# Layer normalisation of the token tiles moved from VectorE to ScalarE, in a two-layer transformer kernel with hand-written engine orders

## The chip, the core and the metric

The kernel runs on one core of a Trainium2 chip. The metric is the device time of one execution, in microseconds. The time before is the median of three runs.

## The reference, cut to what matters

```python
x = L0_attn_X                                   # 4 sequences, 512 tokens, 128 features, float32
xn = layernorm(x)                               # (x - mean) * (var + 1e-5) ** -0.5, no gain, no shift
x = x + causal_attention(xn, Wq, Wk, Wv) + window_transformer(xn, ...)
xn = layernorm(x)
x = x + multi_query_attention(xn, proj_q, proj_k, proj_v, proj_o) + gated_ffn(xn, w_gate, w_up, w_down)
```

The causal attention has one head. The window transformer has two layers, each with 8 heads of width 64, l2-normalised and rotated queries and keys, windows of 64 tokens, and a GELU-gated feed-forward block with a layer normalisation of its own. The multi-query attention has 8 heads with 128-wide keys over all 512 tokens. All matrices are float32; the kernel splits each operand into a high part in fp32r and a low part (the rest), and multiplies high by high, low by high and high by low.

## The kernel before, in words

Everything stays on the core: x sits in `x_tok` (tokens in partitions), its transposed copy in `xresT` (features in partitions). The work is cut into items. An item has a kind and an index, and each engine has a list of the items that it takes part in, in the order in which it issues them. The five lists are strings, `ORDER`, with one letter an item: the n-th occurrence of a letter is the n-th item of its kind. Every engine works its own list strictly in order and waits on semaphores for the items of the others, so whatever stands behind a waiting item waits too. A sixth string, `BANKS`, names the PSUM bank (seven in a ring) of each item of TensorE that needs one. Both strings come from a planner and are not computed in the kernel.

The letters that matter here:
- `T` (aST): statistics of one sequence's tokens. VectorE computes four `bn_stats`, four `bn_aggr` and variance + 1e-5 (L843 to L848); POOL raises it to the power -0.5 into `xrstd` (L559).
- `N` (aLN): VectorE forms (x - mean) * rstd for four 128x128 tiles into `tokbuf` (L857), TensorE transposes them (L1092), ScalarE copies the result into `xresT` (L657) and its high part into `xh` (L660). It occurs 8 times: c = 0 to 3 for the first normalisation of the four sequences, 4 to 7 for the second.
- `L` (aXL): VectorE's low part `xl` (L872). `K`, `Q`, `V`: projections of attention. `S`: scores, then VectorE's row maximum (L927). `E`: ScalarE's exponential (L705). `I`: reciprocal (VectorE, L934) and scaling of the weights (POOL, L602). `R`: transposes of the weights (TensorE, L1152), high part (ScalarE, L737) and low part (VectorE, L944). `O`: weights by values, then `OH` and `OL` (L748, L951). `P`: the output projection.
- `q`, `n`, `a`, `t`: queries and keys of one unit (4 heads of one sequence and layer; there are 16 units, 4 items each): TensorE's projection, ScalarE's square (L765), VectorE's sum and rotation (L992, L1003, L1010), POOL's addition (`q`, L564), POOL's chain of 12 small linked instructions for the inverse norm (`n`, L571 to L582), POOL's scaling of `rot` (`a`, L590), TensorE's transposes (`t`, L1250). `s`, `e`, `i`, `r`, `v`, `w`: scores, exponential, scaling (POOL, L596), transposes (L1281), weights by values (L1298) and output projection of the window attention.
- `W` (aW): one of 12 parts of the window transformer's weights, split on ScalarE (L637) and on VectorE or POOL (L548). `B` (aTB): POOL's rotary tables (L541).
- `F`, `Y`: the result back into token order and out.

`tokbuf` is one buffer: `tok_before` names the item of TensorE that must have read it before it is written again. Where a semaphore is waited for between two small instructions of one engine, the code calls that a link. The first normalisation feeds everything, the window transformer and the causal attention are interleaved up to about 360 us, and what follows is mostly multi-query attention.

Of the kernel before, what the change touches and what calls it, by code (L numbers as in the profile page):

```python
# [57 lines left out]
def f32(ap):  # L58
# [19 lines left out]
    "T": ("aST", [(c,) for c in range(2 * B)]), "N": ("aLN", [(c,) for c in range(2 * B)]),  # L78
# [50 lines left out]
    "SP": (
        "pppppppJpHppppJpJJJpppFFFF"),  # L130
# [4 lines left out]
    "0123456023104306302024102412461326401230451064256034520135423054105231453604536425042362301436516402"  # L135
    "5643065430623505213254025342651030143610416234150460231253421354036104510365243120546416042136023614"
    "3042105604145345042301536210536213064356236135021025340523014653136413243106324652035061542643256412"
    "5361234635012142302460432054362453021632456035143025143012510461354252635240625463064520456150354031"
# [116 lines left out]
def build(nc, io):  # L255
# [15 lines left out]
    n_xn = plan.count("DVE", {"aLN"})  # L271
# [42 lines left out]
    with ExitStack() as ctx:  # L314
        def sb(name, shape, dt=F32):
            return ctx.enter_context(nc.sbuf_tensor(name, shape, dt))
# [43 lines left out]
        xvar, xrstd = sb("xvar", [P, NI]), sb("xrstd", [P, 2, NI])  # L360
# [97 lines left out]
        with nc.Block() as block:  # L458
# [66 lines left out]
            def _(pool_engine):  # L525
# [8 lines left out]
                for item in POOLS:  # L534
# [89 lines left out]
            def _(act_engine):  # L624
                act = Waits(act_engine)
                for item in ACTS:
# [16 lines left out]
                    elif kind == "aLW":  # L643
# [783 lines left out]
```

## Time and profile before

| | |
|---|---|
| median of three runs | 722.52 us (722.27 to 722.86) |
| the profiled execution, its own time | 723.11 us |
| its span in the profile | 721.1 us |
| busy time: TensorE, VectorE, ScalarE, POOL | 676.5, 581.3, 533.3, 499.5 us |
| TensorE's mean granted clock | 0.982 of full speed |

Times in the rows are microseconds from the start of the span. PE is TensorE's matmuls, PEld its weight loads, DVE VectorE, ACT ScalarE, POOL GpSimd. A timeline row is: start, duration, engine, line, operation, out<-in, shapes, count merged into the row, and in brackets how long the engine had been idle before it and whose end released it. Matmuls are pipelined, so that a busy TensorE is not one at its peak.

### The profile page before, as it was taken

The numbers are of one execution on the slowest core, as the hardware profiler recorded it, in microseconds if no ns is written. First come the engines' busy times: TensorE is split into PE (matmuls) and PEld (weight loads), VectorE is DVE, ScalarE is ACT, GpSimd is POOL, SyncE is SP. The second block draws the span as 40 slices with busy tenths as digits, with TensorE's granted clock in tenths as the row PEclk, the third lists the DMA queues.
The fourth block names the chain that finished last, engine by engine and source line by source line (L and its number), as shares of the span: only waits on it lengthen the run. The fifth ranks groups of instructions, "written<-read, shape, count | busy, mean of one in ns | idle before, by whom it ended". The sixth has DMA issues, their size and how long they took to land.

```text
span 721.1 us, 15524 instructions
## 1 busy us (share of the span) xinstructions
PE 676.5 (94%) x5458; PEld 547.5 (76%) x5458; DVE 581.3 (81%) x1297; ACT 533.3 (74%) x1482; POOL 499.5 (69%) x618
## 2 busy tenths in 40 slices
PE   5677999999898999989999999999999999999996
PEld 3456878687676777757788887888888888888884
DVE  5987889788787888879797788899687878878763
ACT  5656897988988889896987676676766667667662
POOL 4997888999989989998868374464454454543451
PEclk9788999999999999999999999999999999999999
DMA  7300010000100000210100000000000000000000
GB/s 216 111 24 1 3 44 2 25 23 24 34 24 1 25 23 24 70 42 3 44 1 2 23 1 1 1 1 16 1 0 1 16 1 1 0 1 16 1 0 15
DMA packets 14988, 15.59 MB, mean 22 GB/s; under 512 B 1728, under 2 KB 12736, under 8 KB 14912
## 3 DMA queue, kind: packets, MB, share of 16 engines
q1 hardware_dynamic: 14912, 14.61, 7.2%
q8 instruction: 44, 0.72, 0.4%
q14 instruction: 32, 0.26, 0.1%
HBM read 7.26 MB, written 1.05 MB: 12 GB/s over the span
## 4 chain that ended last, share of the span: by engine, by line
PE 64%; DVE 6%; ACT 4%; POOL 4%; issue 2%; DVEq 0%; ACTq 0%; POOLq 0%
PE bank L219 15%; PE bank L220 14%; PE bank L221 14%; PE bank L1152 8%; PE bank L1298 3%; PE bank L1272 2%; PE bank L1281 2%; PE y_ps L219 1%; PE bank L1250 1%; PE y_ps L221 1%; PE y_ps L220 1%; ACT weights L712 1%; DVE rot_b L1010 1%; POOL weights L596 1%; DVE sumsq L992 1%
## 5 line engine op out<-in xcount | busy, mean ns | idle before, releaser
L602 POOL TENSOR_TENSOR weights<-weights,inv 128x512 f32<-128x512 f32 (+3 forms) x144 | 143.7, 1006 | 116.1 <-DVE inv L934 115.8
L705 ACT ACTIVATE weights<-bank,negmax 128x512 f32<-128x512 f32 (+3 forms) x144 | 98.4, 683 | 27.0 <-DVE negmax L927 8.1
L927 DVE TENSOR_REDUCE negmax<-bank 128x1 f32<-128x512 f32 (+3 forms) x144 | 94.9, 660 | 15.9 <-PE bank L221 12.5
L944 DVE TENSOR_TENSOR WL<-bank,WH 128x512 fp32r<-128x512 f32 (+3 forms) x144 | 94.0, 656 | 11.8 <-ACT WH L737 7.4
L712 ACT ACTIVATE weights<-bank,wnegmax 128x128 f32<-128x128 f32 x256 | 91.9, 389 | 12.8 <-DVE wnegmax L1017 3.1
L737 ACT CAST WH<-bank 128x512 fp32r<-128x512 f32 (+3 forms) x144 | 82.0, 577 | 23.5 <-PE bank L1152 23.3
L564 POOL TENSOR_TENSOR rot<-rot,rot_b 128x512 f32<-128x512 f32 x64 | 82.8, 1293 | 12.8 <-DVE rot_b L1010 12.6
L1152 PE MATMUL bank<-ident,weights 128*128 128x128 f32 x552 | 84.2, 273 | 1.5 <-DVE rot_b L1010 1.1
L1152 PEld LDWEIGHTS bank<-ident,weights 128*128 128x128 f32 x552 | 67.7, 140 | 18.4 <-DVE rot_b L1010 1.4
L596 POOL TENSOR_TENSOR weights<-weights,winv 128x512 f32<-128x512 f32 x64 | 67.4, 1055 | 6.6 <-DVE winv L1025 6.6
L620 POOL TENSOR_TENSOR HL<-gl,HH 128x512 fp32r<-128x512 f32 (+1 forms) x36 | 46.8, 1300 | 33.4 <-DVE gl L979 33.2
L590 POOL TENSOR_TENSOR rot<-rot,norm_inv 128x512 f32<-128x512 f32 x64 | 68.1, 1065 | 0.0
L219 PE MATMUL bank<-WH,VH 128*128 128x512 f32 (+1 forms) x176 | 62.8, 357 | 0.3 <-DVE WL L944 0.3
L220 PE MATMUL bank<-WL,VH 128*128 128x512 f32 (+1 forms) x176 | 62.0, 353 | 0.0
L221 PE MATMUL bank<-WH,VL 128*128 128x512 f32 (+1 forms) x176 | 62.0, 352 | 0.0
L219 PE MATMUL bank<-KH,QH 128*128 128x512 f32 x128 | 58.5, 457 | 0.1
L712 ACT ACTIVATION_READ_ACCUMULATOR weights<-bank,wnegmax 128x1 f32 x256 | 58.1, 227 | 0.0
L219 PE MATMUL bank<-w_h,hh 128*128 128x256 f32 (+1 forms) x128 | 52.1, 407 | 4.5 <-ACT weights L705 1.8
L992 DVE TENSOR_REDUCE sumsq<-sq 128x8 f32<-128x512 f32 x64 | 43.3, 677 | 13.7 <-ACT sq L765 9.6
L748 ACT CAST OH<-bank 128x512 fp32r<-128x512 f32 x26 | 15.3, 587 | 48.6 <-PE bank L221 48.6
L221 PE MATMUL bank<-KH,QL 128*128 128x512 f32 x128 | 50.6, 395 | 0.0
L220 PE MATMUL bank<-KL,QH 128*128 128x512 f32 x128 | 50.5, 395 | 0.0
(187 smaller groups left out, 1975.6 us busy)
## 6 DMA issues: line engine op xcount, KB each, us to landing
V<-V SPq DMA_DIRECT2D x32, 192.0 KB, 2.9
V<-l_w_all_in SPq DMA_DIRECT2D x6, 259.5 KB, 3.1
gl<-l_w_all_in SPq DMA_DIRECT2D x6, 259.5 KB, 3.1
x_tok<-l_x_in SPq DMA_DIRECT2D x4, 256.0 KB, 5.9
out_dram<-x_tok SPq DMA_DIRECT2D x4, 256.0 KB, 2.3
KT<-l_rotary_in SPq DMA_DIRECT2D x1, 512.0 KB, 4.2
tables<-l_w_all_in SPq DMA_DIRECT2D x1, 512.0 KB, 3.5
tables<-l_w_all_in SPq DMA_DIRECT2D x1, 448.0 KB, 3.3
```

The lines of the kernel that those rows point to most:

```text
L219: nc.tensor.matmul(out, lh, rh, start=start, stop=False)
L220: nc.tensor.matmul(out, lh, rl, start=False, stop=False)
L221: return nc.tensor.matmul(out, ll, rh, start=False, stop=stop)
L564: nc.gpsimd.tensor_tensor(rot[:, i, :], rot[:, i, :], rot_b[:, i % 2, :], ALU.add)\
L596: nc.gpsimd.tensor_tensor(w, w, k, ALU.mult).then_inc(wweights_ready, 1)
L602: nc.gpsimd.tensor_tensor(w, w, inv[:, T % 8:T % 8 + 1].to_broadcast([P, n]), ALU.mult)\
L705: nc.scalar.activation(weights[:, k, 0:n], ps[:, 0:n], ACT.Exp, bias=negmax[:, T % 8:T % 8 + 1], accum_out=rowsum[:, T % 8:T % 8 + 1]).the ...
L712: last = nc.scalar.activation(weights[:, k, c * P:(c + 1) * P], ps[:, c * P:(c + 1) * P], ACT.Exp, bias=wnegmax[:, T % 8, c:c + 1], accum_ ...
L737: nc.scalar.copy(dst, ps[:, 0:n * P].rearrange("p (k q) -> p k q", q=P)).then_inc(act_used, 1)
L927: nc.vector.tensor_reduce(negmax[:, T % 8:T % 8 + 1], bank[:, ring.bank(item), 0:n], AX_X, ALU.max, negate=True).then_inc(max_ready, 1)
L944: nc.vector.tensor_tensor(low, ps[:, 0:n * P].rearrange("p (k q) -> p k q", q=P), f32(high), ALU.subtract).then_inc(dve_used, 1)
L1152: last = nc.tensor.transpose(ps[:, k * P:(k + 1) * P], weights[:, slot_of[item], k * P:(k + 1) * P], ident[:])
```

## The change

ScalarE gets a new kind of item, `z` (aXN), eight of them. It writes the four tiles of `tokbuf` as Identity activations with a scale and a bias for each partition: x * rstd + (-mean * rstd). POOL's part of `T` forms the bias (`xshift`): it multiplies the means by -1, takes the power as before, and multiplies both, linked. VectorE's `N` is gone. All lists and the bank string are laid out anew; apart from `z` on ScalarE and the missing `N` on VectorE each list has the same letters as before, in another order.

```diff
@@ CODES
+    "z": ("aXN", [(c,) for c in range(2 * B)]),
@@ POOL, aST
+                        pool.wait_ge(x_stats, 2 * NI * n_x[item])
+                        link(nc.gpsimd.tensor_scalar(xshift[:, c % 2, :], xmv[:, c % 2, :, 0], -1.0, None, ALU.mult))
                         pool.wait_ge(x_var, n_x[item])
-                        nc.gpsimd.tensor_tensor(xrstd[:, c % 2, :], xvar[:], minus_half[:], ALU.pow)\
+                        link(nc.gpsimd.tensor_tensor(xrstd[:, c % 2, :], xvar[:], minus_half[:], ALU.pow))
+                        nc.gpsimd.tensor_tensor(xshift[:, c % 2, :], xshift[:, c % 2, :], xrstd[:, c % 2, :], ALU.mult)\
                             .then_inc(x_rstd, 1)
@@ ScalarE
+                    elif kind == "aXN":
+                        c = item[1]
+                        b = c % B
+                        act.wait_ge(x_rstd, n_xpow[("aST", c)])
+                        old = tok_before[("aLN", c)]
+                        if old is not None:
+                            act.wait_ge(bank_filled, ring.filled(old))
+                        for i in range(NI):
+                            last = nc.scalar.activation(tokbuf[:, i * P:(i + 1) * P], x_tok[:, b * NI + i, :], ACT.Identity,
+                                                        bias=xshift[:, c % 2, i:i + 1], scale=xrstd[:, c % 2, i:i + 1])
+                        last.then_inc(xn_ready, 1)
@@ VectorE
-                    elif kind == "aLN":
-                        c = item[1]
-                        b = c % B
-                        dve.wait_ge(x_rstd, n_xpow[("aST", c)])
-                        old = tok_before[item]
-                        if old is not None:
-                            dve.wait_ge(bank_filled, ring.filled(old))
-                        for i in range(NI):
-                            last = nc.vector.tensor_scalar(tokbuf[:, i * P:(i + 1) * P], x_tok[:, b * NI + i, :],
-                                                           xmv[:, c % 2, i, 0:1], xrstd[:, c % 2, i:i + 1],
-                                                           ALU.subtract, ALU.mult)
-                        last.then_inc(xn_ready, 1)
@@ ORDER, the first line of each list and the end of TensorE's
 "PE":
-        "NVQKqsqSqSqSSppppNRKQRSSNtqKQtRqtsqtRqsNrOsRZRVSstqrtSqrtSRqvtrqSQRsKsvOpRVZtSqrtsqRtrqStqRssrpswrvS"
+        "NVQKqqsqSqSSSppNRpKQpRSSNtqKQtqtqRtsRqsORVZRSsNtqrtSqrtsRqtSqrvRsSQrKOsvZtpqrtrqsRtStRsSqwqpRrsVsvrs"
...
-        "UQOGRVPRSRFRSOSRSPQRDSRSRSUSDQODRSPRSRSRSOQRSPRSRSRSOQRSPRSRSRSORSRPRSORSRSPRORRPOPF"
+        "RSRSRQURSORSRSPRSDORSRQPRSDSRSORSRQPRSGSRSORSRQPRSUSRSSQORSRSPRSRSRDRORSRSPRSORRRPOPF"
 "ACT":
-        "WWNhVWQKMWqWWEqEWEWpWqWpNqRWEhKWQRENtqKpQptREqtqtRehqNerOReRVEtqetrqERtErqvtrqQREKevOpRetVqrtEqRtreq"
+        "zWWNhVWQKMWMWqWqEEWzqEWpNRWqWpKWQEWRzhENtqKQpptqtERqtRhqeORVzRENetqetrqERtrqterqRvEQreKeOvtpqrtrEqRtt"
 "DVE":
-        "TCNWWLhQKVWSqSTSqSINqITRLqIKIhQRNSTSILqKQRIqssqRiNhqiLsZRsSiRVIqSiSqRIIqvSqRsKsQiIvRZiSVqsIsqSRiqRsi"
+        "TCWWLhQKVWqSTSqSITqLRSIqKQITSRSIhILqKQqIRqRshqRVZRSsisIsLiqSiqRISqiqsRvSsQiIKiZvqIqSRsSsRIiwqiRqsVsv"
 "POOL":
-        "TBBWWWqTWqWIWqIWTnWaqWaIaqaITqIIqinqaiaiaIaqiqIIqnqaiaiaIaqIqiqinqaiaiaIaqIqiqinqamaiaiaqbiqiqiinqad"
+        "TBBWWWqTWqIWTqWInWaWqWaqaIaIqITIqnqaiaiaIaqiqIqinqaiaiaIaqIqIiqinqaiaiaIaqiqiqInmaqiaiaiaqibqqnqaiad"
```

The waits of TensorE's `N` and of VectorE's `aOT` for `tokbuf` now count the items of ScalarE.

## Rows read from the trace of the kernel before

**Rows 1.** Windows: stretch, length, busy us (instructions) by engine, PEclk, DMA share, GB/s.
```profile
0.00:18.00 18.00, 9.18 (x34) 7.09 (x34) 10.37 (x26) 10.02 (x18) 8.59 (x19) 1.00 0.70 217
18.00:36.00 18.00, 11.38 (x49) 8.53 (x48) 17.27 (x49) 11.69 (x27) 16.81 (x20) 0.72 0.38 111
36.00:60.00 24.00, 15.06 (x97) 11.74 (x98) 21.40 (x49) 13.46 (x39) 19.42 (x25) 0.78 0.07 18
60.00:360.00 300.00, 286.28 (x3085) 225.39 (x3085) 248.99 (x561) 258.34 (x823) 273.27 (x377) 0.99 0.09 25
360.00:700.00 340.00, 339.97 (x2129) 283.90 (x2127) 275.30 (x602) 232.68 (x565) 177.23 (x176) 1.00 0.02 5
700.00:721.10 21.10, 14.60 (x72) 10.90 (x70) 7.93 (x15) 7.12 (x15) 4.12 (x4) 0.95 0.04 13
```

The engines stand in the order PE, PEld, DVE, ACT, POOL.

**Rows 2.** Timeline of TensorE, its largest gaps between 18 and 360 us.
```profile
28.15 0.63 PE L1092 MATMUL bank<-ident,tokbuf 128*128 128x128 f32 x4 [1.37 <-DVE tokbuf L857]
...
32.48 0.76 PE L219 MATMUL bank<-xh,wqk_h 128*128 128x512 f32 x1 [2.09 <-DVE xl L872]
...
41.62 1.09 PE L1250 MATMUL bank<-ident,rot 128*128 128x128 f32 x4 [1.65 <-POOL rot L590]
...
57.72 1.08 PE L1092 MATMUL bank<-ident,tokbuf 128*128 128x128 f32 x4 [4.67 <-DVE tokbuf L857]
...
230.96 0.63 PE L1250 MATMUL bank<-ident,rot 128*128 128x128 f32 x4 [1.82 <-POOL rot L590]
```

**Rows 3.** Timeline of VectorE, the normalisations between 18 and 60 us.
```profile
24.69 3.31 DVE L857 TENSOR_SCALAR tokbuf<-x_tok,xmv,xrstd 128x128 f32<-128x128 f32 x4
...
38.01 1.11 DVE L857 TENSOR_SCALAR tokbuf<-x_tok,xmv,xrstd 128x128 f32<-128x128 f32 x4
...
55.24 2.33 DVE L857 TENSOR_SCALAR tokbuf<-x_tok,xmv,xrstd 128x128 f32<-128x128 f32 x4
```

**Rows 4.** Timeline of POOL, its waits between 18 and 60 us and the next instruction.
```profile
29.93 1.27 POOL L564 TENSOR_TENSOR rot<-rot,rot_b 128x512 f32<-128x512 f32 x1 [0.77 <-DVE rot_b L1010]
...
51.67 1.28 POOL L564 TENSOR_TENSOR rot<-rot,rot_b 128x512 f32<-128x512 f32 x1 [0.44 <-DVE rot_b L1010]
...
54.72 1.26 POOL L564 TENSOR_TENSOR rot<-rot,rot_b 128x512 f32<-128x512 f32 x1 [0.83 <-DVE rot_b L1010]
...
59.68 0.29 POOL L571 TENSOR_SCALAR sumsq<-sumsq 128x32 f32<-128x32 f32 x1 [2.70 <-DVE sumsq L992]
60.05 0.22 POOL L572 TENSOR_SCALAR norm_inv<-sumsq 128x32 int32<-128x32 int32 x1
```

**Rows 5.** Timeline of POOL and of TensorE, one `rot` tile near 88 us.
```profile
86.06 1.04 POOL L590 TENSOR_TENSOR rot<-rot,norm_inv 128x512 f32<-128x512 f32 x1
...
88.33 0.60 PE L1250 MATMUL bank<-ident,rot 128*128 128x128 f32 x4
```

**Rows 6.** Groups by line and shape: busy us, mean ns | idle before, releasers.
```profile
L712 ACT ACTIVATE weights<-bank,wnegmax 128x128 f32<-128x128 f32 x256 | 91.9, 389 | 12.8 <-DVE wnegmax L1017 3.1 <-PE bank L1281 2.7 <-issue 1.9
...
L1281 PE MATMUL bank<-ident,weights 128*128 128x128 f32 x256 | 40.0, 279 | 1.6 <-POOL weights L596 0.8 <-ACT weights L712 0.3 <-DVE gl L979 0.3
...
L1298 PE MATMUL bank<-wT,V 128*64 128x64 f32 x1024 | 36.9, 225 | 0.9 <-ACT weights L712 0.5 <-DVE rot_b L1010 0.3
...
L559 POOL TENSOR_TENSOR xrstd<-xvar,minus_half 128x4 f32<-128x4 f32 x8 | 8.3, 1035 | 7.1 <-DVE xvar L848 7.0
...
L737 ACT CAST WH<-bank 128x128 fp32r<-128x128 f32 x4 | 1.1, 272 | 1.1 <-PE bank L1152 1.0
```

**Rows 7.** Timeline, the first tile's normalisation and POOL's first table.
```profile
6.39 1.12 DVE L857 TENSOR_SCALAR tokbuf<-x_tok,xmv,xrstd 128x128 f32<-128x128 f32 x4 [0.44 <-POOL xrstd L559]
...
11.43 6.76 POOL L541 TENSOR_TENSOR tables<-KT,h_tok 128x256 f32<-128x256 f32 x8 [5.08 <-DMA cols<-l_cols_in]
```

**Rows 8.** Timeline of TensorE, two waits after 708 us.
```profile
709.64 0.50 PE L219 MATMUL y_ps<-OH,w_h 128*128 128x512 f32 x1 [0.60 <-DVE OL L951]
710.92 0.47 PE L219 MATMUL bank<-WH,VH 128*128 128x512 f32 x1 [0.31 <-DVE WL L944]
```

More of the change, by code:

```diff
@@ L77 @@
     "d": ("wA", [(k, c) for k in range(S) for c in range(3)]),
-    "T": ("aST", [(c,) for c in range(2 * B)]), "N": ("aLN", [(c,) for c in range(2 * B)]),
+    "T": ("aST", [(c,) for c in range(2 * B)]), "z": ("aXN", [(c,) for c in range(2 * B)]), "N": ("aLN", [(c,) for c in range(2 * B)]),
     "L": ("aXL", [(c,) for c in range(2 * B)]), "K": ("aK", [(c,) for c in range(2 * B)]),
@@ new lines @@
+        "vpptwqrtrqtRqtSqrsOrsRlsvsvsVZtbqrptpqrtrqtsqgrgsgsdsddwtvqrvSptrqtpqtrqsrswfvlRvspstpqrwbrtSqtrtqrq"
+        "svgsgsgvdpdtqdrtpqtrqtsqsrwfvrlrsRsvspptqwbrtrqtvqtsqgrgsgsdsddvtpqrtpqrtsqstrqwrvlrsfvsSptbqtpqtrqt"
+        "qrwgrgvgsvsRsddOdtpqrtpqrtsqtrqfsrZwsvslsvpptqwbrtqrstsqtrqvrsgvgdgdsdptqrtrqtrqtqswsvsflrpXsvrtpqpw"
+        "brNrtvqQrVtQqtgqgsgsKsvddStdttpwRtSrpSrlSRfORrSPrbSRSsRsgOsRgPRgvOrsrSQPvdQdrRSdwSOrRvPSfRSvORwPRSlS"
+        "OGSURbPSQRQGXSDORSRPSRSUQORSGPSRORDRPROSOPSUQSRPSNDRgRgdgdOdRSKSXSQSfPRSRSRSRQORSRSPRSGSORQRSPRVRSUS"
@@ new lines @@
+        "ORSRQRSGSURSNSRFPQORSRDPRSORSRSPQSDRSGRSORSRQPRSUSRSKSORQRSPRSRSDSORQRSPRSRSGSORQRSPRSRSUSORQRSPRVRF"
+        "SGORSRSPQSDRSURSORSRQPRSDSRSORSRQPRSGSRSORSRQPRSUSRSXSQORSRSPRSRSDRSORSRSPRNROQRQPRKGUOSVSPSGSFRSRQS"
+        "RSRSRQURSORSRSPRSDORSRQPRSDSRSORSRQPRSGSRSORSRQPRSUSRSSQORSRSPRSRSDRORSRSPRSORRRPOPF"),
+    "ACT": (
+        "zWWNhVWQKWMWqWqEEWzqEWpNRWqWpKWQEWRzhENtqKQpptqtERqtRhqeORVzRENetqetrqERtrqterqRvEQreKeOvtpqrtrEqRtt"
+        "REeqepRrqEVvreevphtpqrtreqRteqtrEqOrReveveVtbqrteqtrprpqtqregggeetvqrevtrqtpEtqrprqeevhRvptpeqrertqt"
+        "rtbqrEvqegggvetpqertptqtreqreqhvreRrvpeptqebrqtrvtqtqregggevetqrteqtrppqetrqervreevhtqtbppqtrtEqrrqv"
+        "gggRveeeOtpqrtpeqrtrtqJqrhevJeevpptqJbtqretrqtJrvqreevegggJtqrtreqtrtpqqveerepvrteqzbrNrtvqpQrpVtQqt"
+        "qgggKveeEttpteREtrErpReOERrErbEREReOeRRgggOvreEvQrerRQEEOrRvERvEORREOEGRbEQREQGEORzREREEQORGEREORRRO"
+        "EOEQRENERRgggOREKEQEERREREREQORzERERGEOERQRREVREEORRERQGEREYNERQEORREREORREEQERGEREORREQREREKEOERQRR"
+        "EREEOERQRREREGEOERQRREREEOERQRYREVRGEORREEQEREREORREQREREEORREQRGEREEORREQREREEQOERREzEREREROERRERER"
+        "NOQRQRKGOVEYEGEREREQRERERQEREORREREEORREQREREEORREQRGEREEORREQREREQEOERREREREERORREREEORRROY"),
@@ new lines @@
+    "DVE": (
+        "TCWWLhQVKWqSTSqSITqLRSIqKQITSRSIhILqKQqIRqRshqRVZRSsisIsLiqSiqRISqiqsRvSsQiIKiZvqIqSRsSsRIiwqiRqsVsv"
+        "IsisivhwqiqRSiqIqRsmsivskvisZViqiqqssqisdsddwiivqSivqIqssqwfiivmRvhsksiwqiSqqsvqisIssddvidqiqsisqwif"
+        "qmvhsvisRkiqwiqvqssqisdsddviiqiqssqiwqmvsisfikSvihqqIqwqvsssRvsdididiqiqqfsqwsiZvsmishvikqwJqsisqvqs"
+        "isividddJqiqqwsqvissfmsiXiTvkiqwLvqQVQqqssssKvdSidIidwSiRISmISRkfiOISRISSIRsIRsiOiRRssOvSiIvQdidSRwI"
+        "SdIOQRvSIfRSvIORwRSmISOkGISURSIQRIXSTIGOQRSSRISUIRIOQSRGISRIORRROSIOSUISQRISLIRRddSdISOSRISIQKfXSIRS"
+        "RISIRTIRQOSRSIRSIRSIGOIRSRQRIVSUISRIOSRRISRQSIGRSIUFISRQILOSRRIRSIOSRSIRSIQISRGSIRIOSRRIQSUISRSIRSIK"
+        "OIRSRQSIRSIRSIOIRSRQSIRSIRSIGOIRSRQSIRSIRSIUOIRSRQRIVSRFGIOSRSIRSIQISRUISRIOSRRIQSRSIRSIIOSRRIQSRSIG"
+        "SIRIOSRRIQSUISRSIRSIXQTOISRSIRSSIRISRIROSIRSRIRIRLOQRQRKGUOSVSISISFIGSIRRISRSIQSIRUISRQIROSRSIRSIRIO"
+        "SRRIQSRSIRSIIOSRRIQSRSIGSIRIOSRRIQSUISRSIRSQIOSIRSRISIRSIRIROSRSIRSIRIORRROF"),
@@ new lines @@
+    "POOL": (
+        "TBBWWWqTWqIWTqWInWaWqWaqaIaIqITIqnqaiaiaIaqiqIqinqaiaiaIaqIqIiqinqaiaiaIaqiqiqInmaqiaiaiaqibqqnqaiad"
+        "aiaqidiqdqInqamiaiaiaqiqbqniaqadaiadqidqiIqinmaqiaiaqaibqqnqaiadiaiaqdqiqidnmaqaiaiaqibqIqnqaaaaidid"
+        "iqdiqJqnJamqiaiaqaiqibJqnqaiaiaiaqidqddqniamqTiaiqaiabqqnqaaadaIididIimIiIIbIIiiiIdidIdIIImIIbUIITII"
+        "UIIIIIUIIIdddIIIIIITIIIIIIUIIIIIUIIIIIIIIIIUIIIIIIIIIIIIIIIUIIIIIIUIIIIIIIIIIIUIIITIIIIIIIIUIIIIIIIU"
+        "IIIIIIIIIIIIIIUIIIIIIIIIII"),
@@ L129 @@
     "SP": (
-        "pppppppJpHppppJpJJJpppFFFF"),
+        "pppppppJpHppppJJpJJpppFFFF"),
 }
 BANKS = (
[L135 to L138, printed above, removed]
@@ new lines @@
+    "5213025315031260543256132064251635126523032150623645025621536213453643125316430256432542501256142142"
+    "6045103241434623165234154260213605142664506341506341506436250456415634635253164015602140531264142361"
+    "2314536512643542051462501625431630456015240360346503456105301501234160231430430153054215632503425423"
+    "1641364136532415634251645604365035460243562406132456013246510435021450364015230415302146530214653021"
+    "5643520146301245630145236014253601425360145230614251032610425361042536104523610453621053462105436215"
@@ L147 @@
+    "3041265304126530412653041265301246530124536012453612045361204365120436510243651024365102436510243651"
+    "0243651024365102436105243601524361025436102546310254631025460312543061250413625041362504136250413625"
+    "0413625041623504612350461235046123")
 class Plan:
@@ L270, in build @@
     n_xpow = plan.count("POOL", {"aST"})
-    n_xn = plan.count("DVE", {"aLN"})
+    n_xn = plan.count("ACT", {"aXN"})
     n_xl = plan.count("DVE", {"aXL"})
@@ L1088, in _ @@
                         c = item[1]
-                        pe.wait_ge(xn_ready, n_xn[item])
+                        pe.wait_ge(xn_ready, n_xn[("aXN", c)])
                         for i in range(NI):
```

37 lines of the change are left out of this document (3 added, 34 removed).

## The prediction, made before the changed kernel ran

> **What bounds the kernel now.** I read the windows first. TensorE is busy for 339.97 of the 340 us from 360 to 700, and for 286.28 of the 300 us from 60 to 360; in the first 60 us it is busy for 9.18 + 11.38 + 15.06 = 35.6, and in the last 21.1 for 14.60 [rows 1]. So 24.4 us of its idle time lie in the first 60, 13.7 in the 300 behind them, none in the long last stage, and 6.5 at the end. TensorE's work is the same in both kernels (its list has the same 884 items, in another order), and the last stage takes up no slack: each microsecond by which TensorE's list gets ahead before 360 us is a microsecond of the total. The question is what holds it back before that.
>
> The second view is TensorE's gaps in the first 60 us. The largest stand on the normalised tokens: 1.37 us before the transposes of sequence 1, 4.67 before those of sequence 3, and 2.09 before K of sequence 1, which needs the same tokens a step later; 1.65 more stand on POOL's `rot` [rows 2]. The third is VectorE's timeline: four identical 128x128 instructions of L857 take 1.11 us at 38.01, where POOL runs small instructions, but 3.31 at 24.69 and 2.33 at 55.24, where it runs long ones back to back [rows 3]. They read and write SBUF alone. The Trainium skill ("SBUF — State Buffer", section "SBUF: two separate sides") says that VectorE in a two-port mode and GpSimd take a shared port pair as an exclusive lock for a whole instruction, and that ScalarE has ports of its own; the trace agrees with the first half, with its 3.31 against 1.11.
>
> The fourth view is POOL. From 11 to 360 us it is nearly full (16.81 of 18 and 19.42 of 24 in the start, 273.27 of 300 behind it) [rows 1], and of its few gaps before 60 us the four that count wait for VectorE: 0.77, 0.44, 0.83 and 2.70, together 4.74 us [rows 4]. TensorE follows POOL closely: the `rot` tile that POOL scales at 86.06 is done at 87.10, and its transposes run at 88.33 [rows 5], 1.2 us behind.
>
> **The change, part by part.** The prices are in [rows 6] unless another group is named.
>
> VectorE loses the eight groups of L857: 32 instructions. Three groups lie between 18 and 60 us and hold it for 3.31 + 1.11 + 2.33 = 6.75 us [rows 3].
>
> ScalarE gains 32 activations 128x128. None is in this trace with a scale and a bias from SBUF; the nearest are a plain cast of that size at 0.272 us and an exponential with a bias at 0.389. I take 0.33 each, 1.3 us a tile (bounds 1.1 and 1.6). ScalarE is busy for 11.69 of 18 and 13.46 of 24 us in the start [rows 1], so it has the room; in the last stage it is busy for 232.68 of 340. The Trainium skill ("ScalarE: Activation LUTs", section "Rules for kernel authors") speaks against the move: add and multiply belong on VectorE, and an activation costs about 0.3 us plus 0.83 ns per element; an estimate from it is 0.41 us each, 1.6 a tile, the upper bound above, and the sum would move by 0.3 us on the first tile alone.
>
> POOL gains two small instructions a tile. The nearest are the linked ones of the norm, 0.29 and 0.22 us on 128x32, with 0.08 between them [rows 4]; the upper bound is the power, 1.035. Two with their links are 0.65 us a tile (bounds 0.5 and 2.1). The negated mean can run before the variance is there, but POOL is full, so it counts.
>
> First tile: the power, a link, a multiply and ScalarE in place of VectorE make the tokens 0.33 (one linked instruction) + 0.2 us later than at 6.39 + 1.12 [rows 7]. That is hidden, since POOL, which sets the pace, does not start on its tables before their DMA is in, at 11.43 [rows 7]; if it weren't, it would cost 0.5.
>
> The new lists. I counted the letters ahead of the points where TensorE takes a tile from POOL. Ahead of the last `t` of the second unit POOL had 43 items and has 42 (one `i` less, 1.04 us by the like-sized instruction in [rows 5]); TensorE has one `S`, one `r` and one `v` less behind it, about 0.3 + 40.0/64 + 36.9/32 = 2.1 us [rows 6]. So the sum there is:
> - POOL's four waits for VectorE go, since VectorE has 6.75 us less to do: -4.74. (What is late next is POOL itself.)
> - three tiles' small instructions, +1.95, and one item less, -1.04: POOL is 3.83 us earlier.
> - TensorE has 2.1 us less done at that moment: its list is ahead by 1.73 us only.
> - TensorE may come closer behind POOL than 1.2 us: between 0 and -1.2, I take -0.6.
> - Clock: the granted clock is 0.72 and 0.78 from 18 to 60 us, where TensorE is 37% idle [rows 1]; of the levels 1.2 and 2.4 GHz the lower one is granted about half the time. With fewer gaps some of it comes back: 0 to -2, I take -0.5.
> - From 60 to 360 us 13.7 us of idle time stay, the largest piece 1.82 us [rows 2]: 0, with bounds of 3 either way, as every piece depends on the new order.
> - The end: behind the last `S` come O R R R P O in place of P R O R R P O. TensorE now waits 0.60 us for `OL` before the P and 0.31 for `WL` before the last O [rows 8]. The third R (40.0/64 = 0.6 us) fills the first wait, and its pair of high and low copies lengthens the second by about as much: 0. I take +0.2, since ScalarE has one copy more behind `OH`; bounds -0.5 and +1.
>
> Sum: -1.73 - 0.6 - 0.5 + 0 + 0.2 = -2.6 us. The profiled execution took 723.1 us (span 721.1 and 2.0 around it), which becomes 720.5; the median of the runs is 0.6 below it, so 722.5 becomes 719.9.
>
> **The rivals.**
> First, full relief: POOL gives way more than I count, as its queue is laid out to deliver when needed, and TensorE's gaps of 1.37, 2.09 and 4.67 us all go, less three times 0.65. With the end's 0.2 that is -6.0 us, 716.5. For it speaks that all three stand directly on the normalised tokens; against it the 1.2 us between POOL and TensorE.
>
> Second, given back: the lead of the start turns into waits on POOL before 360 us. Up to that point POOL must do the same work, and in this trace it has only 26.7 us free in 300 [rows 1], while the new lists put POOL's scaling of the last attention units some 3 to 4 us further ahead of TensorE's list. Then nothing changes: 722.5.
>
> Third, the other side: POOL's queue becomes the bound. Ahead of the second `R` of the third causal sequence (its tenth in all) POOL had 57 items and has 59: a `q` of 1.27 [rows 4] and an `a` of 1.04 [rows 5] more, with 1.95 of small instructions 4.3 us, while TensorE's list ahead is the same within 0.4. If VectorE's relief doesn't close POOL's gaps (they may wait for a chain through ScalarE, whose queue now holds a group of activations that itself waits for POOL, with everything behind it), 4.3 less the 1.2 of slack and 0.4 of work is +2.7, with the end's 0.2 +2.9: 725.4. It decides from the point at which less than about 1.5 us of the 4.74 are won back. For it speaks that POOL is the fullest engine up to 360 us; against it that each of the four gaps names VectorE.
>
> That the change doesn't do what it says can be left out: the instructions are moved as told. Identity runs here already (L806) without a table load of its own, so no load is added.
>
> **How the numbers follow.** A measurement of this kernel can tell about 0.2%, 1.4 us. The forecast has a chance of 0.45, full relief 0.13, given back 0.20, POOL as bound 0.22. The first two are faster by more than that: 0.58; the third is the same: 0.20; the last is slower: 0.22. The predicted time is that of the forecast, 719.9. Its own terms, the middle apart, span 717.5 to 721.5 by the bounds above; the range reaches to full relief and beyond the middle's 3 us on one side, and to the slow rival on the other: 715.0 to 725.5.
>
> **What would show it.** In the profile of the changed kernel: no L857 on VectorE and 32 activations of 0.27 to 0.41 us; TensorE's wait before its fourth group of token transposes shrinks from 4.67 us to below 1.5; POOL's waits for VectorE between 25 and 60 us fall from 4.74 to about 1; the clock from 18 to 60 us rises above 0.75; TensorE's idle time before 60 us falls by about 2, with 13 to 15 us between 60 and 360 and 6.5 to 7.5 in the last 21. The prediction is wrong if idle time on POOL before 60 us stays and TensorE waits for `rot` or `weights` in its place (third), or if the idle time from 60 to 360 grows by what the start wins (second). It is wrong in its mechanism if the start isn't earlier and the total still falls.

## The result, and the profile after

The changed kernel takes 730.54 us (median of 4 runs, 729.52 to 731.20), the kernel before 722.69 beside it: 1.0104 times as long, 95% interval 1.0092 to 1.0116, so 7.9 us slower. The forecast was 719.9 us with a range up to 725.5: the time moved the other way and lies above the range. The profiled execution took 730.6 us, its span 728.6.

The windows of the changed kernel, with the columns and stretches of [rows 1]:

```profile
0.00:18.00 18.00, 7.95 (x27) 6.39 (x28) 9.14 (x20) 10.28 (x20) 9.18 (x21) 1.00 0.70 217
18.00:36.00 18.00, 13.37 (x62) 10.39 (x60) 16.58 (x53) 13.77 (x34) 16.75 (x24) 0.81 0.40 111
36.00:60.00 24.00, 16.29 (x117) 12.26 (x117) 20.02 (x37) 17.54 (x47) 21.51 (x31) 0.93 0.07 17
60.00:360.00 300.00, 280.55 (x3046) 219.77 (x3049) 246.71 (x552) 254.54 (x819) 272.50 (x372) 0.99 0.09 25
360.00:700.00 340.00, 337.43 (x2102) 280.85 (x2100) 267.63 (x577) 237.88 (x570) 177.10 (x180) 1.00 0.02 5
700.00:728.60 28.60, 21.90 (x113) 16.87 (x111) 14.78 (x31) 13.08 (x31) 8.25 (x8) 0.97 0.04 10
```

By TensorE's idle time the start went as forecast: before 60 us it fell from 24.4 to 22.4, and the granted clock rose from 0.72 and 0.78 to 0.81 and 0.93. The loss shows behind it: from 60 to 360 us TensorE is idle for 300 - 280.55 = 19.45 us, where it was 13.72, and from 360 to 700 for 2.6, where it was 0.03. Over the whole span TensorE is idle for 6.5 us more and busy for 1.0 us more. Length less busy time in each stretch gives the table that the rest of this text uses; the last rows are of experiments below.

| TensorE's idle us | 0 to 60 | 60 to 120 | 120 to 240 | 240 to 300 | 300 to 360 | 360 to 480 |
|---|---|---|---|---|---|---|
| before | 24.4 | 1.2 | 6.6 | 1.1 | 4.8 | 0.0 |
| changed | 22.4 | 4.9 | 6.0 | 2.4 | 6.2 | 2.6 |
| e1, old lists | 24.0 | 1.2 | 6.6 | 1.2 | 5.5 | 1.1 |
| e4, new to 60 us | 21.1 | 5.0 | 5.9 | 1.2 | 5.6 | 1.1 |
| e6, new to 300 us | 21.4 | 4.6 | 6.2 | 4.7 | 3.6 | 1.1 |
| e10, new to 40 us | 23.3 | 1.2 | 5.8 | 1.3 | 5.1 | 0.0 |
| e12, new to 60 us | 23.1 | 5.4 | 5.8 | 1.2 | 5.1 | 0.0 |

(e10 and e12 keep tiles 4 to 7 on VectorE, so their last two columns stand apart from e4's.)

The waits of TensorE in the changed kernel, summed: what it waited for, us in total, times, longest.

```profile
PE bank L1095 <- ACT tokbuf L665: 10.1, 2, 8.9
PE bank L1253 <- POOL rot L594: 8.7, 7, 3.1
PE bank L219 <- DVE gl L982: 3.6, 5, 1.2
PE bank L219 <- ACT weights L720: 3.2, 2, 2.1
...
PE bank L219 <- DVE OTL L1033: 2.1, 1, 2.1
```

The second line is the one to look at. The same wait in the kernel before is this one:

```profile
PE bank L1250 <- POOL rot L590: 3.5, 2, 1.8
```

TensorE now waits seven times, not twice, for the tile that POOL scales. Three of the seven, 5.0 us together, lie before 60 us, where TensorE's idle time fell all the same; behind 60 us it is 3.7 us, where it was 1.8, so these waits by themselves are a third of the 5.7 us by which TensorE's idle time grew from 60 to 360 us. The rest of the list is short waits on VectorE and ScalarE. The timeline of TensorE shows where the largest of both kinds stand:

```profile
37.05 0.66 PE L1095 MATMUL bank<-ident,tokbuf 128*128 128x128 f32 x4 [1.20 <-ACT tokbuf L665]
...
40.82 0.99 PE L1253 MATMUL bank<-ident,rot 128*128 128x128 f32 x4 [3.12 <-POOL rot L594]
...
64.24 0.63 PE L1253 MATMUL bank<-ident,rot 128*128 128x128 f32 x4 [2.45 <-POOL rot L594]
...
301.83 0.47 PE L219 MATMUL bank<-OTH,w_h 128*128 128x512 f32 x1 [2.07 <-DVE OTL L1033]
...
320.55 0.46 PE L219 MATMUL bank<-nH,w_h 128*85 128x512 f32 x1 [1.23 <-ACT gl L833]
...
368.68 0.66 PE L1253 MATMUL bank<-ident,rot 128*128 128x128 f32 x4 [0.93 <-ACT weights L727]
...
470.88 0.50 PE L219 MATMUL bank<-KH,QH 128*128 128x512 f32 x1 [1.09 <-ACT weights L720]
```

The wait of 4.67 us before the fourth group of token transposes [rows 2] is gone. POOL's timeline around the wait at 64.24, the fifth `rot` tile:

```profile
61.84 1.26 POOL L568 TENSOR_TENSOR rot<-rot,rot_b 128x512 f32<-128x512 f32 x1
63.05 1.04 POOL L594 TENSOR_TENSOR rot<-rot,norm_inv 128x512 f32<-128x512 f32 x1
64.06 1.49 POOL L600 TENSOR_TENSOR weights<-weights,winv 128x512 f32<-128x512 f32 x1
65.51 1.04 POOL L594 TENSOR_TENSOR rot<-rot,norm_inv 128x512 f32<-128x512 f32 x1
```

POOL has no gap here. Its scaling ends at 63.05 + 1.04 = 64.09, and TensorE starts at 64.24, 0.15 us later. In the kernel before, the same tile was scaled and transposed later, and TensorE did not wait for it:

```profile
65.13 1.05 POOL L590 TENSOR_TENSOR rot<-rot,norm_inv 128x512 f32<-128x512 f32 x1
...
67.16 0.60 PE L1250 MATMUL bank<-ident,rot 128*128 128x128 f32 x4
```

So POOL is 66.18 - 64.09 = 2.1 us earlier here and TensorE, whose list has two items less ahead of this point, 2.9 us. TensorE's list won more than POOL's, and the lead shows as a wait. POOL's lead itself did not last. The end of its n-th scaling of a `rot` tile (start and duration of its row added), in us:

| end of POOL's scaling | 5th | 8th | 12th | 16th |
|---|---|---|---|---|
| before | 66.18 | 71.97 | 91.11 | 112.29 |
| changed | 64.09 | 70.34 | 88.92 | 112.61 |
| e10 | 64.83 | 70.62 | 88.56 | 109.73 |
| e12 | 63.98 | 72.35 | 90.79 | 111.94 |

Ahead of the 12th the changed list of POOL has 56 items for 57, ahead of the 16th the same 72. Of the 2.2 us of lead at the 12th, one item of 1.04 us comes back, and two waits for VectorE take most of the rest. They are 2.95 us in the changed kernel,

```profile
94.21 0.83 POOL L606 TENSOR_TENSOR weights<-weights,inv 128x384 f32<-128x384 f32 x1 [1.78 <-DVE inv L937]
...
97.20 1.27 POOL L568 TENSOR_TENSOR rot<-rot,rot_b 128x512 f32<-128x512 f32 x1 [1.17 <-DVE rot_b L1013]
```

and 1.56 before:

```profile
93.98 1.29 POOL L564 TENSOR_TENSOR rot<-rot,rot_b 128x512 f32<-128x512 f32 x1 [0.85 <-DVE rot_b L1010]
...
96.97 1.28 POOL L564 TENSOR_TENSOR rot<-rot,rot_b 128x512 f32<-128x512 f32 x1 [0.71 <-DVE rot_b L1010]
```

POOL's own waits for VectorE between 18 and 60 us, 4.74 us before [rows 4], have shrunk, to one for ScalarE and one for VectorE:

```profile
28.31 1.11 POOL L548 TENSOR_TENSOR w_l<-gl,w_h 128x519 fp32r<-128x519 f32 x1 [0.42 <-ACT w_h L641]
...
58.04 0.30 POOL L575 TENSOR_SCALAR sumsq<-sumsq 128x32 f32<-128x32 f32 x1 [1.36 <-DVE sumsq L995]
```

That is 1.78 us, so 2.96 of the 4.74 were won. The second of them stands at the head of the chain for the inverse norm that the tile of 64.24 needs, so part of TensorE's wait there goes back to VectorE. POOL was kept better fed and was still the engine that TensorE waited for.

Behind 300 us three of TensorE's waits name ScalarE at a moment when it changes its function. It loads a table when it goes from the exponential (`weights`) to the GELU (`gl`) or back; both kernels have 17 loads of 1.28 us, one at the start and 16 at such changes, but at other places. ScalarE's loads before the three waits:

```profile
318.51 1.28 ACT L833 ACT_TABLE_LOAD   x1
...
365.82 1.28 ACT L727 ACT_TABLE_LOAD   x1
...
468.76 1.28 ACT L720 ACT_TABLE_LOAD   x1 [0.87 <-DVE negmax L930]
```

TensorE's waits at 320.55, 368.68 and 470.88 end 2.0 to 2.9 us behind the start of these loads, and are 3.25 us together. In the kernel before no wait of TensorE over 0.25 us that names ScalarE lies so close behind a load between 240 and 480 us. That the loads cause these waits is a reading of the traces; no run changed the place of a load alone.

The first tile, on POOL, ScalarE and TensorE:

```profile
5.15 0.36 POOL L560 TENSOR_SCALAR xshift<-xmv 128x4 f32<-128x4 f32 x1 [3.73 <-DVE xmv L861]
5.59 1.19 POOL L562 TENSOR_TENSOR xrstd<-xvar,minus_half 128x4 f32<-128x4 f32 x1
6.86 0.20 POOL L563 TENSOR_TENSOR xshift<-xshift,xrstd 128x4 f32<-128x4 f32 x1
```

```profile
7.10 1.65 ACT L665 ACTIVATE tokbuf<-x_tok,xshift,xrstd 128x128 f32<-128x128 f32 x4 [5.09 <-POOL xshift L563]
```

```profile
8.89 1.09 PE L1095 MATMUL bank<-ident,tokbuf 128*128 128x128 f32 x4 [8.89 <-ACT tokbuf L665]
```

A tile takes ScalarE 1.65 us, 0.41 an instruction and not the 0.33 forecast. POOL's pair costs (5.59 - 5.15) + (0.08 + 0.20) = 0.72 us a tile, where 0.65 was forecast. The tile lies just above the forecast's upper bound of 1.6. The tokens are ready at 8.75 where they were at 7.51 [rows 7]: 1.24 us later, and not the forecast 0.5. POOL starts on its tables at 11.46, where it was 11.43. The Trainium skill ("ScalarE: Activation LUTs", section "Rules for kernel authors") gives about 0.3 us plus 0.83 ns an element, an estimate of 0.41; the trace agrees.

### The profile page after: what moved, and what is told of

It is laid out like the page before. It is cut to its first block and busy times, and to the rows that moved or that the text cites. A ratio compares the mean times of both kernels' runs of the same rounds, so it can differ in the third digit from the quotient of the medians.

```text
span 728.6 us, 15590 instructions
## 1 busy us (share of the span) xinstructions
PE 677.5 (93%) x5458; PEld 546.5 (75%) x5458; DVE 574.9 (79%) x1265; ACT 547.1 (75%) x1514; POOL 505.3 (69%) x634
## 5 line engine op out<-in xcount | busy, mean ns | idle before, releaser
L600 POOL TENSOR_TENSOR weights<-weights,winv 128x512 f32<-128x512 f32 x64 | 69.2, 1081 | 10.7 <-DVE winv L1028 10.5
L1253 PE MATMUL bank<-ident,rot 128*128 128x128 f32 x256 | 40.1, 280 | 11.4 <-POOL rot L594 8.7
```

## The experiments

Theory A at the start was that the new order of the lists loses the time, not the instructions moved; its rival, B, that the moved instructions lose it. Later theories are named where they come up. Times are medians, and each ratio is against the kernel before run on the same chip, whose medians were 722.1 to 722.8. As these differ by up to 0.7 us, kernels are compared with each other by what each lies over or under its own baseline: the changed kernel is at +7.9 us. Differences are taken before rounding.

**The move and the lists, apart.** e1 is the changed code on the old lists, with `z` put in at eight places of ScalarE's list and `N` taken from VectorE's. e2 is the old code on the new lists.

```diff
 # e1: ORDER and BANKS of before, and
-    "DVE": "TCNWWLhQKVWSq..."
+    "DVE": "TCWWLhQKVWSq..."
-    "ACT": "WWNhVWQKMWqWWEqEWEWp..."
+    "ACT": "zWWNhVWQKMWqWWEqEWEWpz..."
 # e2: ORDER and BANKS of after, code of before, and
-    "ACT": "zWWNhVWQKWMWqWqEEWzq..."
+    "ACT": "WWNhVWQKWMWqWqEEWq..."
-    "DVE": "TCWWLhQVKWq..."
+    "DVE": "TNCWWLhQVKWq..."
```

e1, expected:

> The lists and banks of the kernel before; only the normalisation is moved (N taken out of VectorE's list, z put into ScalarE's, POOL forms the shift). Theory A (the new layout of the lists between 60 and 480 us loses the time, the move itself does not): 719 to 724 us. Theory B (the move costs it: ScalarE's group of 1.65 us in place of VectorE's 1.1, POOL's three linked instructions in place of one): 728 us or more.

Measured: 724.43 us, ratio 1.0032 (1.0020 to 1.0044).

e2, expected:

> The lists and banks of the changed kernel, but the normalisation stays on VectorE as in the kernel before (N put into VectorE's list where ScalarE had z, POOL forms only the power). Theory A: as slow as the changed kernel or slower, 729 to 735 us. Theory B: 724 us or less.

Measured: 738.31 us, ratio 1.0209 (1.0184 to 1.0234). Both go against theory B, and both lie outside the spans that theory A gave, e1 by 0.4 us and e2 by 3.3. The order is the larger part, but the move is not free: on the old lists it costs 2.3 us, where a gain was forecast. The new lists without the move cost 16: they are laid out for it, so e2 does not price the order by itself. From e1 to the changed kernel, the same code on other lists, the time grows by 5.6 us. (The changed lists begin as in the kernels' own strings here; three of the lines printed in the section on the change, of ScalarE, of VectorE and of TensorE's end, have slips of a letter or two.)

**Banks.** e3 is the changed kernel with another assignment of PSUM banks (the string `BANKS` alone).

> The changed kernel with another string of PSUM banks, each item in the bank that comes free first; the lists stay. Theory A, with the order of the items as the cause: within 2 us of the changed kernel's 730.5. Rival C (the loss is in the bank string, as an item of TensorE waits for the last reader of its bank, such as VectorE's gl before the third up projection): 725 us or less.

Measured: 729.21 us, ratio 1.0094 (1.0079 to 1.0110), its interval overlaps that of the changed kernel (1.0092 to 1.0116). The changed kernel's bank string is not the cause, or of no more than about 1 us.

**Which stretch of the lists.** e4, e5 and e6 run the changed code with lists spliced from the changed kernel's and e1's: the items that start before a time in one order, the rest in the other. The times are approximate, and the banks were assigned anew where the order of TensorE's list asked for it.

```diff
 # e4: lists of after up to 60 us, then e1's order of what is left
 # e5: lists of e1 up to 300 us, then the order of after
 # e6: lists of after up to 300 us, then e1's order
-ORDER = {...}
+ORDER = {engine: prefix(first[engine], t) + rest(second[engine])}
```

> The changed kernel's lists for what starts before 60 us, then the order of the lists of e1_move_only. Theory A says that the start of the new lists is no loss: within 2 us of e1_move_only, 720 to 725 us. If the loss is laid down in the first 60 us and only shows later (POOL's queue in another order), 728 us or more.

Measured: 724.55 us, ratio 1.0030 (1.0019 to 1.0040).

> The changed kernel's code with e1's lists until 300 us and the changed kernel's order from there on. Theory A (the new lists lose in the stretch from 60 to 300 us, behind POOL's queue): within 2.5 us of e1, 723 to 727. Rival D (they lose everywhere alike, or mostly after 300 us): 727 to 731.

Measured: 724.74 us, ratio 1.0031 (1.0018 to 1.0044).

> The changed kernel's code with its own lists until 300 us and e1's order from there on. Theory A (the loss lies from 60 to 300 us): stays near the changed kernel, 727 to 731. Rival D (the loss lies mostly after 300 us): 724 to 726.5.

Measured: 727.27 us, ratio 1.0067 (1.0052 to 1.0082).

e5 fits theory A, and e6 lies at the edge of it. The new order behind 300 us costs nothing when the old one leads up to it (e5 is at +2.2, e1 at +2.3), and 3.1 us when the new one does (the changed kernel at +7.9, e6 at +4.7). What the new order does from 60 to 300 us costs 2.4 (e4 is at +2.4). The costs of stretches therefore don't add up; a state of the queues is handed on at 300 us. What exactly is handed on was not separated.

**POOL's queue (theory P).** p1 and p2 lighten POOL in both kernels: the add of the rotated halves and the scaling by the norm cover half of the columns, and the second half of the chain of 12 small instructions for the inverse norm is left out, so part of the result is missing.

```diff
-nc.gpsimd.tensor_tensor(rot[:, i, :], rot[:, i, :], rot_b[:, i % 2, :], ALU.add)
+nc.gpsimd.tensor_tensor(rot[:, i, 0:256], rot[:, i, 0:256], rot_b[:, i % 2, 0:256], ALU.add)
-r = rot[:, i, :].rearrange("p (h d) -> p h d", d=DH)
+r = rot[:, i, 0:256].rearrange("p (h d) -> p h d", d=DH)
 # and the six linked instructions of the chain's second half left out
```

> The kernel before with POOL's work lightened: its add of the rotated halves and its multiplication by the norm cover half of the columns, and the second Newton round is left out (all three leave part of the result out). Theory P (POOL's queue sets the pace only in the changed kernel): little falls, 717 to 722. Rival Q (POOL's queue sets the pace of both alike): as much falls as in p2.

Measured: 717.60 us, ratio 0.9930 (0.9915 to 0.9945).

> The changed kernel with the same lightening of POOL. Theory P (POOL's queue is what the changed kernel waits for): falls by 5 to 9 us, to 721 to 726, and the gap to p1 shrinks from 8 to 5 or less. Rival L (the order of the lists loses on the other engines): the gap to p1 stays 7 to 9, 725 to 730.

Measured: 721.54 us, ratio 0.9985 (0.9975 to 0.9994). The kernel before gains 4.9 us, the changed one 8.9, and the gap between them shrinks from 7.9 to 3.9. About half of the loss hangs on POOL's load. That POOL sets the pace in the changed kernel only, as theory P has it, does not hold: its load costs the kernel before 4.9 us as well. In p2, the summed waits of TensorE for POOL hold one line where the changed kernel has 8.7 us for `rot` alone:

```profile
PE bank L1278 <- POOL weights L594: 0.9, 1, 0.9
```

p3 takes POOL's two new instructions out of the changed kernel; the shift is set to zero once at the start, so the mean is not subtracted.

```diff
-link(nc.gpsimd.tensor_scalar(xshift[:, c % 2, :], xmv[:, c % 2, :, 0], -1.0, None, ALU.mult))
-link(nc.gpsimd.tensor_tensor(xrstd[:, c % 2, :], xvar[:], minus_half[:], ALU.pow))
-nc.gpsimd.tensor_tensor(xshift[:, c % 2, :], xshift[:, c % 2, :], xrstd[:, c % 2, :], ALU.mult)
+nc.gpsimd.tensor_tensor(xrstd[:, c % 2, :], xvar[:], minus_half[:], ALU.pow)
```

> The changed kernel without POOL's two new instructions: the shift is a constant zero, so the mean is not subtracted from the tokens. Theory P (POOL's queue is a bound of the changed kernel): falls by 1.5 to 3 us, 727.5 to 729. Rival L (the pair lies beside other work): 730 to 731.

Measured: 728.49 us, ratio 1.0084 (1.0059 to 1.0109), 2.2 us nearer to its baseline than the changed kernel. The two instructions are 0.56 us a tile, 0.72 with their links, so 2.2 us for the three tiles between 18 and 60 us. The median is what theory P expects, but the four runs lie between 727.1 and 731.0 us and the interval overlaps that of the changed kernel (1.0092 to 1.0116): the saving is not shown clear of noise.

p4 is e1 with the lightening of p1 and p2.

> e1 (the change on the lists of before) with the lightening of POOL of p1 and p2. If POOL's queue and the order of the lists each carry a part of the 7.9 us: p1 plus 1 to 2.5 us, 718.5 to 720, and so 1.5 to 3 us under p2. If POOL carries all that the order costs: equal to p2, 721 to 722.

Measured: 717.97 us, ratio 0.9946 (0.9931 to 0.9961), below the span expected. Against their own baselines p1 is at -4.9, p4 at -4.1 and p2 at -1.0. With POOL lightened the move costs 0.8 us, within the noise of the two, where it costs 2.3 with POOL as it is. The order still costs 3.1, and that part stays when POOL is lightened.

**Which tiles (theory M).** From here on each token tile has an engine of its own: those in `ON_DVE` are normalised by VectorE as before, the others by ScalarE with a shift from POOL.

```diff
+        if kind == "aLN" and engine == "DVE":
+            return [x for x in items if x[1] in ON_DVE]
+        if kind == "aXN":
+            return [x for x in items if x[1] not in ON_DVE]
 # e7: ON_DVE = (4, 5, 6, 7)   e8: (0, 1, 2, 3)   e9: (0, 1, 2, 4, 5, 7)
```

> The lists of before; token tiles 0 to 3 (the first layer's) normalised by ScalarE with the shift from POOL, tiles 4 to 7 by VectorE as before. Theory M (of the 2.3 us that e1 loses, the part after 300 us belongs to tiles 4 to 7, whose transposes then wait for ScalarE): 722.3 to 723.4. Rival F (the later first tile costs it all): 724 to 725.

Measured: 722.84 us, ratio 1.0001 (0.9992 to 1.0011).

> The lists of before; tiles 0 to 3 by VectorE as before, tiles 4 to 7 by ScalarE with the shift from POOL. Theory M: 723.4 to 724.6. Rival F: 722 to 722.8.

Measured: 724.65 us, ratio 1.0031 (1.0021 to 1.0041), 0.05 us above the span. Theory M holds: e1's loss is, but for 0.4 us, that of tiles 4 to 7. In e8 TensorE stands still for them inside the stretch that was full before [rows 1], here in its timeline:

```profile
437.77 0.63 PE L1139 MATMUL bank<-ident,tokbuf 128*128 128x128 f32 x4 [1.08 <-ACT tokbuf L692]
```

> The lists of before; tiles 3 and 6 alone go to ScalarE, the other six stay with VectorE. If the move pays where VectorE has other work due at that moment and costs where ScalarE has, this one is at or under the kernel before: 720.8 to 722.5. If each tile moved costs alike (e1's 2.3 us over 8 tiles), 722.6 to 723.3.

Measured: 721.43 us, ratio 0.9983 (0.9973 to 0.9992). Two tiles moved at places that suit them gain 1.4 us, where all eight lose 2.3. A cost alike for each tile is refuted. The place in ScalarE's list counts in this too: tile 3 stands where e1 has it, tile 6 seven items further on.

**The head start.** e10 takes the changed kernel's lists for 40 us and then the lists of before, with tiles 4 to 7 on VectorE. e12 differs from it in one thing: the changed order is kept until 60 us. Where their lists for POOL part:

```diff
 # behind the first 23 items: e10, then e12
-IaqaITqIIqinqaiaiaIaqiqIIqnqaiaiaIaqIqiq
+qaIaIqITIqnqaiaiiaIaqiqIIqnqaiaiaIaqIqiq
```

> The changed kernel's lists for the first 40 us, then the lists of before; tiles 0 to 3 by ScalarE with the shift from POOL, tiles 4 to 7 by VectorE. Theory P (what the new order gains ahead of 60 us is given back behind POOL's queue by 120 us): as e7, 721.5 to 723.5. Rival K (the head start stays where the old order follows): 717 to 720.

Measured: 720.24 us, ratio 0.9975 (0.9965 to 0.9986), between the two expectations.

> As e10, but the changed kernel's lists are kept until 60 us instead of 40 before the lists of before follow (tiles 4 to 7 by VectorE again). If what gives the head start back is the changed kernel's order between 40 and 60 us: 722 to 724, 2 to 3 us over e10. If it is the order from 60 us on: as e10, 719.5 to 721.

Measured: 722.36 us, ratio 1.0000 (0.9991 to 1.0010), at +0.1 where e10 is at -1.9, so 1.9 us over it: the first alternative, at its lower edge. The windows of e10 and of e12 from 60 to 120 us:

```profile
60.00:120.00 60.00, 58.79 (x670) 48.24 (x669) 50.65 (x112) 50.99 (x179) 53.88 (x83) 1.00 0.06 15
```

```profile
60.00:120.00 60.00, 54.58 (x632) 44.07 (x632) 49.18 (x109) 49.77 (x174) 53.05 (x76) 1.00 0.06 15
```

TensorE's idle time here is 1.2 us in e10 and 5.4 in e12, and POOL is busy for 0.8 us less in e12. Over their whole lists e12 waits more for POOL's `rot` than e10, 8.1 us against 5.3:

```profile
PE bank L1297 <- POOL rot L619: 8.1, 5, 3.2
```

```profile
PE bank L1297 <- POOL rot L619: 5.3, 4, 3.0
```

So the changed order between 40 and 60 us takes work from in front of the `rot` tiles behind 60 us: ahead of the fifth TensorE has 47 items in e12 and 49 in e10, and it waits 2.43 us for the tile. A few microseconds on, POOL waits in its turn, 1.09 us for VectorE's `winv`, which it does not in e10:

```profile
68.52 1.04 POOL L625 TENSOR_TENSOR weights<-weights,winv 128x512 f32<-128x512 f32 x1 [1.09 <-DVE winv L1072]
```

By its 16th scaling POOL is 2.2 us later in e12 than in e10, with the same items done (the table above), which is the size of what e12 loses. e10 waits 4.0 us for a token tile at 56 us instead and is still faster: its POOL is 2.6 us ahead of the kernel before and stays so.

**Better versions.** e13 is e10 with tile 6 on ScalarE as well; its list has the tile where e1 has it, not, as the expectation says, where e9 has it. e11 and e14 rearrange the lists of e9 and e13 by many small moves.

> As e10, with tile 6 on ScalarE too, at the place where e9 has it. If the gains of e9 and e10 add up: 719 to 720. If tile 6 is worth nothing here: as e10, 720 to 720.6.

Measured: 720.16 us, ratio 0.9973 (0.9964 to 0.9983).

> e9's assignment (tiles 3 and 6 on ScalarE, the others on VectorE), with the lists of before rearranged by many small moves on ACT's, VectorE's, POOL's and TensorE's list, each kept where it shortened the chains worked out from the durations in the traces. If the order is what carries the time, and not the engine of eight token tiles: 711 to 718. If the order of before leaves nothing: 720 to 723.

Measured: 720.52 us, ratio 0.9977 (0.9967 to 0.9986).

> e13's assignment, with its lists rearranged by many small moves as e11's were. As e11 gave about 1 us over e9 where the worked-out chains gave 10, 716.5 to 719.5 here; if the many moves carry nothing, 719 to 720.5.

Measured: 720.70 us, ratio 0.9977 (0.9968 to 0.9986), 0.2 us above both spans. e13 is the fastest median of all, 0.27% under the kernel before and some 10 us under the changed one; tile 6 adds nothing that can be told from e10. In e11 the chains, worked out from the durations in the traces, promised 10 us more than e9; against their own baselines e9 is at -1.4 and e11 at -1.6, which cannot be told apart. In e14 the many moves gave nothing either (-1.6, e13 -2.1).

## Why the prediction was wrong

Lined up, the spliced kernels divide the 7.9 us, each taken against its own baseline: e10 at -1.9 (the new start, with the first layer's tiles on ScalarE); the order of 40 to 60 us, +1.9 (e12); the second layer's tiles on ScalarE, +2.3 (e4); the order of 60 to 300 us, +2.4 (e6); the order behind it, +3.1 (the changed kernel). Each step is the difference to the kernel before it, so that they add up is no check; but no two neighbours' intervals overlap. As e5 shows, the last two steps depend on each other.

By the prediction's own steps:
- *What bounds the kernel*, POOL up to 360 us with TensorE close behind: supported, and it was the reason against the forecast. p1 shows that even the kernel before is 4.9 us shorter with POOL lightened.
- *POOL's four waits go, -4.74, so that POOL is 3.83 us earlier*: right in kind, too large. Waits of 0.42 and 1.36 us are left, so 2.96 were won, and at the point counted, the eighth `rot` tile, POOL is 71.97 - 70.34 = 1.6 us earlier. TensorE starts that tile's transposes at 71.89, where it was 75.17, with the 2.1 us of work less that was counted: its list is ahead by about 1.2 us, where the forecast had 1.73 and 0.6 more for following closer.
- *The moved instructions*: 0.41 us against 0.33 on ScalarE, 0.72 against 0.65 for POOL's pair. Small; ScalarE's 1.65 us a tile lies just above its upper bound of 1.6, POOL's pair within its bounds.
- *First tile, hidden, at most 0.5*: it is 1.24 us late, but POOL starts on its tables at 11.46 where it was 11.43. That fits a hidden delay, as does e7, which has the first four tiles on ScalarE and takes 722.84 us against 722.80.
- *Clock, -0.5*: it came back as forecast, to 0.81 and 0.93; what that is worth in microseconds no run shows. TensorE idled 2.0 us less before 60 us, as forecast.
- *From 60 to 360 us, 0 with 3 either way*: **this step failed.** It was +5.7. The prediction had one list comparison at two early points and no argument for the 300 us behind them, and yet treated the lead won by 60 us as kept. It had itself named what would take it back (its second rival), and what would go further (its third), but counted them as alternatives to the gain. They happened on top of it: the start was gained and then given back (POOL's lead was gone at its 16th scaling), and then more was lost.
- *From 360 to 700 us, nothing*: the other half of the failed step, +2.5 us of idle time where no bound stood. In e8, on the old lists, TensorE waits here for a token tile that ScalarE now writes. In the changed kernel it does not: 2.0 of the 2.5 us are the waits at 368.68 and 470.88, each behind a table load on ScalarE. The stage had room for neither.
- *The end, +0.2*: 6.7 us idle against 6.5. Right, and as counted: the wait for `OL` of 0.60 us is now 0.16, the one for `WL` of 0.31 is 0.92 [rows 8], and a later wait for `OL` is 1.47 us in both kernels.
- *The third rival*, POOL as the bound, had part of the mechanism: TensorE waits for `rot`, and the seven waits are there. It had a chance of 0.22 and a price of 2.9 us, decided by whether POOL's gaps close. They closed by 2.96 us, and it came about all the same, so its condition was wrong. Its price covered one point of the list; lightening POOL takes away 3.9 of the 7.9 us over the whole list (p1, p2), and nothing in the prediction covered the 3.1 us that the order costs with POOL lightened (p4 against p2).

What stays open: which waits make up these 3.1 us. From 240 to 480 us TensorE idles 3.5 us more in p2 than in p4. In that stretch p2 has four waits over 0.25 us that name ScalarE and end within 3 us of the start of a table load, 4.4 us together, and p4 has none. That makes the place of the table switches in ScalarE's new list the nearest candidate; VectorE's `OTL` and `gl` are named too. No experiment changed one of these alone.

## What to carry to other kernels

When an engine is relieved, ask which engine the next wait will name, and price the relief by what that engine can follow with: here VectorE was relieved, POOL won less than half of what was counted and lost it again, and a lead of TensorE over POOL is only a wait that comes later. When a change brings new hand-written orders, the order can be the larger part of the change: splice old and new orders at a few times and run the pieces before crediting the instructions that moved. A stretch that shows no idle time is no proof that it takes additions: here a group of ScalarE put in front of what TensorE needed, or a table load at another place, was enough for a wait. And differences below 1 us between runs on different chips need each chip's own baseline beside them: e11 seemed 0.9 us faster than e9 by medians and is 0.2 faster by baselines.

## What the hardware showed that was not expected

An activation of 128x128 from SBUF with scale and bias both from SBUF starts every 0.41 us, its record 0.488; the same work on VectorE took 0.28 an instruction (1.12 for four [rows 7]) with POOL idle and up to 0.83 beside long POOL instructions [rows 3]. ScalarE's 1.65 us a tile was the same in the four tiles that start before 60 us, whatever POOL did. And a kernel with TensorE waiting 4.0 us at one place (e10) beat the one without that wait (e12) by 1.9 us: the sum of idle time before a point says little as long as the engine that feeds TensorE is not further on as well.
